# Attention's first slots reordered, and feed-forward rows turned by VectorE from a blocked layout in DRAM

## The chip, the cores and the metric

The kernel runs on the 8 cores of one Trainium2 chip. Each core works on 2 of the 16 sequences (4096 tokens) and no core waits for another. The metric is the device time of the slowest core in microseconds (us). In every row below the engines are PE (TensorE: matmuls and the transposes done as matmuls), DVE (VectorE), ACT (ScalarE), POOL (GpSimd) and SP (SyncE, which here only issues DMAs); each runs its own program in order and waits on semaphores.

## What is computed

`gla` is a gated linear attention with 16 heads of 64; the second layer picks, for each of 64 slots, the best token of every group of 16 (`perm`), sends it through a small network and scatters the result back.

```python
h = rmsnorm(x, g_attn)                       # x: 16 x 2048 x 1024
q, k = l2norm(h @ Wq), l2norm(h @ Wk); v = h @ Wv; alpha = sigmoid(h @ Wg)
S = alpha * S + k v^T;  o = S q              # per head, over time
x2 = x + o @ Wo
h2 = rmsnorm(x2, g_ffn)
a = x2 + (silu(h2 @ w1) * (h2 @ w2)) @ w3    # w1, w2: 1024 x 2736
y = layernorm(x + a)
logits = einsum('..btd,des->..btes', groups_of_16(y), controller) + tie
perm = logits == max(logits over a group)
sel = einsum('..btd,..btes->..besd', groups_of_16(y), perm)
inner = relu(einsum('..besd,desf->..besf', sel, f1) + bias)
out = layernorm(y + scatter(einsum('..besf,esfd->..besd', inner, f2), perm))
```

## The kernel before

**Tiling.** A row is a block of 128 tokens: 32 rows (`NS`) in 8 tiles of 4 rows (512 tokens). The hidden width of 2736 is cut into 22 chunks `mc` (21 of 128 and a rest).

**Phase A, attention** (functions `tensor_A`, `vector_A`, `scalar_A`, and the attention parts of the GpSimd and SyncE programs) runs in 37 slots. Slot s projects row s (G, Q, K as two head groups each, and V), runs the attention of row s-4 and the output projection of row s-5, and normalizes and transposes row s+4: `xsq` on ScalarE, `xnorm` on VectorE (L829), 8 transposes of 128x128 on TensorE (`xtr`, L311, into a PSUM bank), and an eviction `hevict` on VectorE (L834) that multiplies by the gain. Slots 0 to 3 only project, since no attention is due yet. Their V projections, 64 matmuls for tile 0, stand in one block at the end of slot 3. The weights arrive by SP's DMAs as 16 pieces of f32 (`WJOBS`), with the x rows 4 to 7 in between, and are cast to bf16 by VectorE, ScalarE and GpSimd (`VCASTS`, `SCASTS`, `GCASTS`). In each slot from 5 on, x2 of one row is formed by VectorE in two halves (`x2half`, L945), stored to `x2d`, and x2+x is stored to `xsd`. The tail slots 33 to 36 also run the first 11 of the feed-forward chunks of tile 0.

**Phase B, feed-forward**, goes by tiles. In the w12 phase (22 chunks) TensorE makes h2@w1 (L570) and h2@w2 (L576), ScalarE takes the silu of the one, and VectorE multiplies the two into `UB` (`umul`, L1034). TensorE runs at most about one chunk ahead of `umul`, as the PSUM banks are few. In the w3 phase (4 rows) TensorE does 44 matmuls a row (L648), VectorE adds the stored x2+x row (`XSL`, L1100) and applies the layer norm, and the row y is stored to `y1d`. During the w12 phase of tile t the rows of tile t+1 are prepared: an SP load `X2L<-x2d`, a square on ScalarE (`hsq`), `hinv` on GpSimd, `hnorm` on VectorE (L1008), 8 PE transposes (`h2transpose`, L542), and `h2evict` on VectorE (L1013). Each y row is transposed as well for the logits, by 8 PE transposes (`y1tr`, L591) and a copy on VectorE (`yevict`, L1038). In tiles 0 to 3 GpSimd issues, behind its four `hinv`, two DMAs that turn 4 MB of expert weights f1 and f2 into bf16 copies in DRAM (`f1d`, L1570, and `f2d`, L1574, 2 MB each): the staging.

**Phase C**, selection, experts and scatter, reads rows from `y1d` and works through rounds of 16 selections.

The order of all this is written out by hand in each engine's program. GpSimd's DMAs are on one queue (q0 in the profile) and SP's on another (q1); both are served by the same 16 DMA engines.

Of the kernel before, what the change touches and what calls it, by code (L numbers as in the profile page):

```python
# [15 lines left out]
DFF = 2736  # L16
# [32 lines left out]
def build_nc():  # L49
# [29 lines left out]
    def sb_in(stack):  # L79
# [74 lines left out]
    SL = [sbt("SL%d" % i, [128, TW], BF16) for i in range(2)]  # L154
# [65 lines left out]
        "v_pad s_bss g_bra g_br v_hn v_h2 p_h2 p_w1 p_w2 p_w3 s_silu v_u v_z v_bst v_bag g_rsa g_rs g_wt v_y1 "  # L220
        "p_y1t v_y1t p_lg v_lg v_gm v_pm p_pt v_pt "
# [77 lines left out]
    def tensor_A(e):  # L299
# [4 lines left out]
        def xtr(n):  # L304
            e.wait_ge(S["v_xn"] if n < NS else S["v_hn"], n % NS + 1)
            if n > 0:
                e.wait_ge(S["v_ht"], min(n, NS))
            if n > NS:
                e.wait_ge(S["v_h2"], n - NS)
            for kc in range(NKC):  # L310
                i = e.transpose(PTB[:, kc * 128:(kc + 1) * 128], XN[n % 2][:, kc * 128:(kc + 1) * 128],  # L311
                                CN["ident"][:, :])
            i.then_inc(S["p_x"] if n < NS else S["p_h2"], 1)
# [4 lines left out]
        for s in range(NSLOT):  # L318
# [11 lines left out]
            def fproj(bank, wt, m, h, done):  # L330
                if s < 4:
                    e.wait_ge(*wcast(m, h // 2))
# [5 lines left out]
            def vproj(bank, half, j=j):  # L338
                if s == 3 and j == 0:
                    e.wait_ge(*wcast("V", 2 * half))  # L340
                    e.wait_ge(*wcast("V", 2 * half + 1))
# [15 lines left out]
            def ktr(g):  # L357
                e.wait_ge(S["g_k"], 8 * mt + 4 * g + 4)
                if g == 0:
                    e.wait_ge(S["v_ht"], min(NS, s + 4))  # L360
                    if s > NS - 4:
                        e.wait_ge(S["v_h2"], min(4, s + 4 - NS))
# [1560 lines left out]
```

## Time and profile before

| | us |
|---|---|
| median of 3 runs | 2062.45 (2062.19 to 2066.25) |
| the profiled execution | 2065.52 |
| its span on core 5, the slowest | 2064.0 (cores 2053.6 to 2064.0) |
| PE busy | 1970.0 (95%) |
| DVE busy | 1156.1 (56%) |
| ACT busy | 837.2 (41%) |
| POOL busy | 560.8 (27%) |

The granted TensorE clock is 0.992 to 0.995 of full speed on every core. In time, on core 5: slots 0 to 3 end at 118.6, the attention slots run at 23 us each to about 770, the tail slots to about 852, the feed-forward to 1751 (about 76 us of w12 phase and 38 us of w3 phase for each full tile), and phase C to 2064. A timeline row gives the start, the length and the engine; the bracket at its end is how long the engine had been idle before, and what it had waited for.

### The profile page before, as it was taken

To read this page: it belongs to the slowest core of one execution; us is meant where nothing else is said; L and a number is where in the kernel's file an instruction comes from. 1 tells how busy PE (TensorE), PEld (TensorE's weight loads), DVE (VectorE), ACT (ScalarE), POOL (GpSimd) and SP (SyncE) were. 2 spreads that over 40 slices of the span, in tenths; PEclk is the share of its full clock that TensorE was granted. 3 is DMA by queue.
4 is the path that set the end of the run, shared out by engine and by line. 5 is a ranking of instruction groups with operands and counts; after the bars stand their busy time and mean duration, and the time that the engine had idled before them with its cause. 6 is when DMAs were issued, how large, how long until landed. Compare 5 with 4: busy or idle time off the path is not lost.

```text
span 2064.0 us, 43732 instructions; the slowest of 8 cores (2053.6 to 2064.0 us)
## 1 busy us (share of the span) xinstructions
PE 1970.0 (95%) x14624; PEld 952.6 (46%) x14624; DVE 1156.1 (56%) x2045; ACT 837.2 (41%) x1519; POOL 560.8 (27%) x743
## 2 busy tenths in 40 slices
PE   5799999999999998999999999999999999899998
PEld 2244444444444444444444444444444444784333
DVE  4757777777787885343333334243333323676776
ACT  4656666666666551202112020201102010786776
POOL 3524444344433332100100000000000001455664
PEclk9999999999999999999999999999999999999999
DMA  9545766745521237390623517000010106436533
GB/s 259 156 65 70 94 93 91 92 68 88 88 60 37 63 110 197 125 144 26 78 62 49 96 19 112 25 23 31 23 41 13 41 2 209 151 116 183 164 136 123
DMA packets 97750, 187.03 MB, mean 91 GB/s; under 512 B 17776, under 2 KB 45552, under 8 KB 95696
## 3 DMA queue, kind: packets, MB, share of 16 engines
q0 software_dynamic: 37504, 74.46, 24.4%
q1 hardware_dynamic: 60032, 109.79, 16.6%
q8 instruction: 126, 2.06, 0.4%
q14 instruction: 88, 0.72, 0.1%
HBM read 192.25 MB, written 75.86 MB: 130 GB/s over the span
## 4 chain that ended last, share of the span: by engine, by line
PE 78%; DVE 8%; issue 5%; DMA 4%; ACT 3%; SPq 1%; DVEq 0%; POOL 0%; ACTq 0%; POOLq 0%
PE PK L570 14%; PE PK L576 14%; PE PK L648 11%; PE PK L334 10%; PE PK L771 5%; PE PK L343 5%; PE PK L353 4%; PE PK L715 3%; PE PK L753 3%; DMA XSL<-xsd 3%; DVE BF L874 2%; PE PK L699 2%; DVE AM L906 1%; PE PK L395 1%; DVE SS L921 1%
## 5 line engine op out<-in xcount | busy, mean ns | idle before, releaser
L1377 ACT ACTIVATE SL<-PK 128x512 bf16<-128x512 f32 (+1 forms) x176 | 105.1, 597 | 762.9 <-PE PK L570 737.0
L1034 DVE TENSOR_TENSOR UB<-SL,PK 128x512 bf16<-128x512 bf16 x168 | 115.3, 686 | 387.7 <-PE PK L576 386.1
L570 PE MATMUL PK<-H,W 128*128 128x512 bf16 x1344 | 317.7, 379 | 0.4 <-issue 0.4
L576 PE MATMUL PK<-H,W 128*128 128x512 bf16 x1344 | 317.5, 379 | 0.0
L648 PE MATMUL PK<-W,UB 128*128 128x512 bf16 x1344 | 298.2, 379 | 3.1 <-DVE ZB L1100 3.1
L576 PEld LDWEIGHTS PK<-H,W 128*128 128x128 bf16 x1344 | 131.5, 98 | 158.6
L648 PEld LDWEIGHTS PK<-W,UB 128*128 128x128 bf16 x1344 | 128.4, 98 | 159.8 <-issue 10.9
L570 PEld LDWEIGHTS PK<-H,W 128*128 128x128 bf16 x1344 | 127.9, 98 | 147.0 <-issue 3.4
L1536 POOL TENSOR_TENSOR QT<-QR,EQ 128x512 bf16<-128x512 bf16 x64 | 75.8, 1184 | 407.6 <-ACT EQ L1295 407.6
L334 PE MATMUL PK<-HT,WQ 128*128 128x512 bf16 x512 | 121.9, 381 | 8.2 <-ACT UF L1241 6.0
L353 PE MATMUL PK<-WO,OT 128*128 128x512 bf16 x512 | 122.8, 383 | 0.7 <-ACT QR L1259 0.6
L343 PE MATMUL PK<-WV,HT 128*128 128x512 bf16 x512 | 122.4, 384 | 0.9 <-issue 0.5
L334 PE MATMUL PK<-HT,WG 128*128 128x512 bf16 x512 | 120.3, 390 | 2.2 <-DVE HT L834 1.6
L334 PE MATMUL PK<-HT,WK 128*128 128x512 bf16 x512 | 121.9, 381 | 0.0
L1100 DVE TENSOR_TENSOR ZB<-PK,XSL 128x512 f32<-128x512 f32 x64 | 44.2, 690 | 133.3 <-PE PK L648 82.6
L1404 ACT CAST SE<-PK 128x512 bf16<-128x512 f32 x160 | 84.3, 593 | 65.8 <-PE PK L715 63.4
L1449 POOL TENSOR_SCALAR stats<-stats 128x1 f32<-128x1 f32 x32 | 7.8, 243 | 371.3 <-ACT HN L1366 371.2
L1562 POOL TENSOR_SCALAR RS<-BAG 128x1 f32<-128x1 f32 x32 | 7.1, 221 | 371.0 <-DVE BAG L1111 371.0
L867 DVE TENSOR_SCALAR UF<-UF 128x512 f32<-128x512 f32 x64 | 38.7, 605 | 92.7 <-ACT UF L1241 92.2
L921 DVE TENSOR_TENSOR SS<-TS,EE 128x256 bf16<-128x256 f32 x128 | 79.8, 624 | 14.0 <-DVE TS L918 0.9
L906 DVE TENSOR_TENSOR AM<-PK,kmaskc 128x512 bf16<-128x512 f32 x128 | 82.0, 681 | 5.3 <-PE PK L378 5.3
L874 DVE TENSOR_TENSOR_SCAN BF<-UF 128x512 f32<-128x512 f32 x64 | 82.2, 1284 | 1.7 <-ACT UF L1245 1.5
(173 smaller groups left out, 3142.3 us busy)
## 6 DMA issues: line engine op xcount, KB each, us to landing
y<-OU SPq DMA_DIRECT2D x32, 512.0 KB, 3.4
w12d<-w POOLq DMA_DIRECT2D x10, 1024.0 KB, 16.3
W<-w12d POOLq DMA_DIRECT2D x5, 2048.0 KB, 11.7
x2d<-permreg SPq DMA_DIRECT2D x32, 256.0 KB, 2.1
xsd<-permreg SPq DMA_DIRECT2D x32, 256.0 KB, 2.5
XSL<-xsd SPq DMA_DIRECT2D x32, 256.0 KB, 3.0
f1d<-f POOLq DMA_DIRECT2D x4, 2048.0 KB, 24.3
f2d<-f POOLq DMA_DIRECT2D x4, 2048.0 KB, 43.4
```

Source lines behind the costliest of these rows:

```text
L334: i = e.matmul(bank[:, :], wt[:, kc, h * 128:(h + 1) * 128], ht[:, kc, :], start=(kc == 0), stop=(kc == NKC - 1))
L343: i = e.matmul(bank[:, :], ht[:, kc, j * 128:(j + 1) * 128], WV[:, kc, half * 512:(half + 1) * 512], start=(kc == 0), stop=(kc == NKC - 1))
L353: i = e.matmul(bank[:, :], OT[w % 2][:, kc, :], WO[:, kc, half * 512:(half + 1) * 512], start=(kc == 0), stop=(kc == NKC - 1))
L570: i = e.matmul(PK[b1][0:rows, :], W12[:, wslice(0, kc, mc)], H2[t % 2][:, kc, :], start=(kc == 0), stop=(kc == NKC - 1))
L576: i = e.matmul(PK[b2][0:rows, :], W12[:, wslice(1, kc, mc)], H2[t % 2][:, kc, :], start=(kc == 0), stop=(kc == NKC - 1))
L648: i = e.matmul(PZ[half][:, :], UB[:, kc, a * 128:(a + 1) * 128], W3[:, kc, half * 512:(half + 1) * 512], start=(kc == 0 and half == 0), st ...
L771: i = e.matmul(PK[6 + half][:, :], PX[p % 3][:, b, a * 128:(a + 1) * 128], IB[(p * 8 + b) % IBR][:, half * 512:(half + 1) * 512], start=(b ...
L874: e.tensor_tensor_scan(bf[:, :], UF[h % 2][:, :], UF[h % 2][:, :], 0.0, ALU.add, ALU.bypass).then_inc(S["v_scan"], 1)
L906: e.tensor_tensor(AM[g][hh][:, :, :], (PS0, PS1)[hh][:, :].rearrange("p (a n) -> p a n", n=128), CN["maskc"][:, :].rearrange("p n -> p () ...
L921: e.tensor_tensor(SS[g][(cc + 1) % 3][:, :, :], TS[g][:, :, :], EE[mt % 2][:, 2 * mj + c + 1, 4 * g:4 * g + 4].rearrange("p a -> p a ()") ...
L1034: e.tensor_tensor(UB[:, mc, :], SL[k % 2][:, :], PK[b2][:, :], ALU.mult).then_inc(S["v_u"], 1)
L1377: e.activation(SL[k % 2][0:rows, :], PK[w12bank(t, mc)[0]][0:rows, :], AF.Silu).then_inc(S["s_silu"], 1)
```

## The change

**Start.** The transposes of x rows 0 to 3 have a buffer and a PSUM bank each. The first G piece is cast in two halves. In slots 0 to 2 the G projection of the next slot is done at the end of the slot, in two spare banks. The eight V groups of tile 0 go one by one into slots 2 (three), 3 (three) and 4 (two). Three Q casts move from VectorE to ScalarE, and the x rows 4 to 7 are loaded one or more weight pieces later.

**h2.** The square, `hinv` and `hnorm` of h2 move for all 32 rows into the attention slots from 6 on. `hnorm` works in place on x2, ahead of `xnorm` on VectorE; the store to `x2d` follows it and so holds the normalized row. A row is read back by four DMAs, each to 32 partitions in pieces of 512 bytes, so that one VectorE transpose of 32x32 blocks over the whole row (and a multiply by the gain, `h2row`) gives the transposed layout. The feature order within a chunk is another one now, and w1, w2, the controller and the gain are laid out to match (`byrow`).

**y rows.** They are read back from `y1d` in the same way (`ypload`, four DMAs each) and transposed by VectorE (`yrowtr`) in chunks 1, 3, 5 and 7 of the next tile. All PE transposes of phase B are gone. The logits of the last tile are computed in round 1 of phase C.

**What moves with it.** GpSimd has no `hinv` in phase B, so the staging is issued at the top of tiles 0 to 3.

```diff
@@ feed-forward rows
-    def hnorm(e, n):
-        e.wait_ge(S["g_br"], n + 1)
-        if n >= 2:
-            e.wait_ge(S["p_h2"], n - 1)
-        e.tensor_scalar(HN[n % 2][:, :], X2L[n % 2][:, :], ST[:, 32 + n:33 + n], 32.0,
+    def hnorm(e, w):
+        e.wait_ge(S["g_br"], w + 1)
+        e.wait_ge(S["g_xs"], w + 1)
+        e.tensor_scalar(X2[w % 2], X2[w % 2], ST[:, 32 + w:33 + w], 32.0,
                         ALU.mult, ALU.mult).then_inc(S["v_hn"], 1)
+    def h2row(e, n):
+        e.wait_ge(S["d_x2l%d" % (n % 2)], 64 * (n // 2 + 1))
+        e.transpose(h2rows(n).rearrange("p k (q t) -> p q k t", t=32), hrow(n)[:, :]).then_inc(S["v_tr"], 1)
+        e.wait_ge(S["v_tr"], n + 1)
+        e.tensor_tensor(h2rows(n), h2rows(n), GF[:, :].rearrange("p c -> p c ()").broadcast_to([128, NKC, 128]),
                         ALU.mult).then_inc(S["v_h2"], 1)
+    def yrowtr(e, n):
+        e.wait_ge(S["d_xf%d" % (n % 2)], ypcount(n))
+        e.transpose(yrows(n).rearrange("p k (q t) -> p q k t", t=32), HN[n % 2][:, :]).then_inc(S["v_y1t"], 1)
@@ vector_A, each slot
+            if w > 0:
+                hnorm(e, w - 1)
             if s + 4 < NS:
                 xnorm(s + 4)
@@ vector_B
-                if t > 0 and mc == 3:
-                    yevict(e, 4 * t - 2)
-                if t > 0 and mc == 6:
-                    yevict(e, 4 * t - 1)
+                if t > 0 and mc in (1, 3, 5, 7):
+                    yrowtr(e, 4 * t - 4 + mc // 2)
                 if t + 1 < NT and mc in (15, 17, 19, 21):
-                    h2evict(e, 4 * (t + 1) + (mc - 15) // 2)
+                    h2row(e, 4 * (t + 1) + (mc - 15) // 2)
@@ the GpSimd program of phase B (the staging f1stage(t), f2stage(t) stands right behind)
-            if t + 1 < NT:
-                for i in range(4):
-                    hinv(e, 4 * (t + 1) + i)
@@ SP, loads of rows
+        def hload(n):
+            e.wait_ge(S["d_s2%d" % (n % 2)], 16 * (n // 2 + 1))
...
+            for g in range(4):
+                e.dma_start(out=prow(hrow(n), g), in_=drow(x2d, n, g)).then_inc(S["d_x2l%d" % (n % 2)], 16)
+        def ypload(n):
+            e.wait_ge(S["d_y1%d" % (n % 2)], 16 * (n // 2 + 1))
+            if n >= 2:
+                e.wait_ge(S["v_y1t"], n - 1)
+            for g in range(4):
+                e.dma_start(out=prow(HN[n % 2], g), in_=drow(y1d, n, g)).then_inc(S["d_xf%d" % (n % 2)], 16)
@@ SP, top of tile t
-                for i in range(2 if t == 0 else 0, 4):
-                    x2load(4 * (t + 1) + i)
+                for i in ((2, 3) if t == 0 else (0, 1)):
+                    hload(4 * (t + 1) + i)
             if t > 0:
+                ypload(4 * t - 2)
+                ypload(4 * t - 1)
                 e.wait_ge(S["v_pm"], t)
                 pmstore(t - 1)
+                if t + 1 < NT:
+                    hload(4 * (t + 1) + 2)
+                    hload(4 * (t + 1) + 3)
```

**TensorE at the start.** The V block of tile 0 (L343 before, L377 after), at the end of slot 3. Before:

```order
38 L334 MATMUL PK<-HT,WK 128x512 x8
39 L434 MATMUL PK<-SQ,kbdm 128x512
40 L311 MATMUL PK<-kident,XN 128x128 x8
41 L439 MATMUL PK<-SK,kbdm 128x512
42 L343 MATMUL PK<-WV,HT 128x512 x64
43 L368 MATMUL PK<-kident,KT 128x128 x4
44 L334 MATMUL PK<-HT,WG 128x512 x16
```

After, the end of slot 2 and the start of slot 3:

```order
29 L371 MATMUL PK<-HT,WG 128x512 x16
30 L377 MATMUL PK<-WV,HT 128x512 x8
31 L476 MATMUL PK<-SQ,kbdm 128x512
32 L377 MATMUL PK<-WV,HT 128x512 x8
33 L481 MATMUL PK<-SK,kbdm 128x512
34 L377 MATMUL PK<-WV,HT 128x512 x8
35 L371 MATMUL PK<-HT,WQ 128x512 x8
36 L377 MATMUL PK<-WV,HT 128x512 x8
```

The block of 64 has become groups of 8 that stand between other work, and the 16 G matmuls have moved ahead of the slot's end.

**VectorE in an attention slot.** From the last steps on Q and K (L897, L900) to the eviction of the row's transposes and the second half of x2 (L945 before, L963 after). Before:

```order
477 L897 SCALAR_TENSOR_TENSOR LQ<-LQ,BF 128x512
478 L900 SCALAR_TENSOR_TENSOR LK<-LK,BF 128x512
479 L829 TENSOR_SCALAR XN<-XP,stats 128x1024
480 L906 TENSOR_TENSOR AM<-PK,kmaskc 128x512 x2
```

After, with `hnorm` as the row of L1040:

```order
482 L917 SCALAR_TENSOR_TENSOR LQ<-LQ,BF 128x512
483 L920 SCALAR_TENSOR_TENSOR LK<-LK,BF 128x512
484 L1040 TENSOR_SCALAR permreg<-permreg,stats 128x1024
485 L849 TENSOR_SCALAR XN<-XP,stats 128x1024
486 L926 TENSOR_TENSOR AM<-PK,kmaskc 128x512 x2
```

One instruction is put ahead of `xnorm`, and all behind it follow in the old order.

**GpSimd in the feed-forward.** L1449 and L1451 are `hinv`, L1562 and L1564 (after: L1643, L1645) the inverse deviation of a y row in the w3 phase. Before, tile 1:

```order
350 L1449 TENSOR_SCALAR stats<-stats 128x1
351 L1451 TENSOR_TENSOR stats<-stats,kcols 128x1
352 L1449 TENSOR_SCALAR stats<-stats 128x1
353 L1451 TENSOR_TENSOR stats<-stats,kcols 128x1
354 L1570 DMA f1d<-f 1024x1x1024
355 L1574 DMA f2d<-f 1024x1x1024
356 L1562 TENSOR_SCALAR RS<-BAG 128x1
357 L1564 TENSOR_TENSOR RS<-RS,kcols 128x1
```

After, the same tile:

```order
401 L1643 TENSOR_SCALAR RS<-BAG 128x1
402 L1645 TENSOR_TENSOR RS<-RS,kcols 128x1
403 L1655 DMA f1d<-f 1024x1x1024
404 L1659 DMA f2d<-f 1024x1x1024
405 L1643 TENSOR_SCALAR RS<-BAG 128x1
406 L1645 TENSOR_TENSOR RS<-RS,kcols 128x1
```

The two staging DMAs stood behind the norms of chunks 12 to 19; they now follow at once on the last y row of tile 0.

**SP's queue at the top of tile 1.** The last y store of tile 0 and what is issued behind it. Before:

```order
112 L1800 DMA y1d<-Y 128x1024 [waits v_y1]
113 L1771 DMA XSL<-xsd 128x1024
114 L1754 DMA X2L<-x2d 128x1024 [waits v_hn] x4
115 L1775 DMA pmd<-permreg 8x8x256 [waits v_pm]
116 L1775 DMA pmd<-permreg 8x8x256
```

After:

```order
124 L1880 DMA y1d<-Y 128x1024 [waits v_y1]
125 L1846 DMA XSL<-xsd 128x1024
126 L1822 DMA X2L<-x2d 32x4x256 [waits d_s20,v_tr]
127 L1822 DMA X2L<-x2d 32x4x256 x3
128 L1822 DMA X2L<-x2d 32x4x256 [waits d_s21,v_tr]
129 L1822 DMA X2L<-x2d 32x4x256 x3
130 L1843 DMA HN<-y1d 32x4x256 [waits d_y10,v_y1t]
131 L1843 DMA HN<-y1d 32x4x256 x3
132 L1843 DMA HN<-y1d 32x4x256 [waits d_y11,v_y1t]
133 L1843 DMA HN<-y1d 32x4x256 x3
```

Four pieces stand for each row, and the loads of two y rows come behind those of two h2 rows.

## Rows read from the trace of the kernel before

**Rows 1.** The page's first part: engine, busy time, share, instructions.

```profile
PE 1970.0 (95%) x14624; PEld 952.6 (46%) x14624; DVE 1156.1 (56%) x2045; ACT 837.2 (41%) x1519; POOL 560.8 (27%) x743
```

**Rows 2.** Chain in time order (start, us, engine, line), and groups by line (busy, mean ns).

```profile
880.23 0.45 PE PK L542 x8
880.68 1.73 PE PK L570 x8
...
L542 PE MATMUL PK<-kident,HN 128*128 128x128 bf16 x224 | 17.1, 219 | 0.0
L591 PE MATMUL PK<-kident,Y 128*128 128x128 bf16 x256 | 19.5, 219 | 2.2 <-DVE H L1038 2.2
```

**Rows 3.** Timeline of PE: starts of slots 0 and 4, and the V block.

```profile
22.39 5.67 PE L334 MATMUL PK<-HT,WG 128*128 128x512 bf16 x16 [1.58 <-DVE HT L834]
...
101.53 5.30 PE L343 MATMUL PK<-WV,HT 128*128 128x512 bf16 x16
...
118.58 3.61 PE L334 MATMUL PK<-HT,WG 128*128 128x512 bf16 x16 [0.60 <-ACT VT L1306]
```

**Rows 4.** Windows: length; busy of PE, PEld, DVE, ACT, POOL (instructions); clock, DMA share, GB/s.

```profile
41.00:63.00 22.00, 15.19 (x60) 5.92 (x58) 13.03 (x21) 12.70 (x24) 12.32 (x10) 0.86 0.95 289
63.00:82.00 19.00, 12.82 (x61) 5.21 (x60) 14.69 (x22) 12.70 (x24) 10.60 (x9) 0.98 0.58 170
...
400.00:600.00 200.00, 195.47 (x1678) 95.14 (x1677) 156.20 (x315) 125.83 (x239) 80.54 (x85) 1.00 0.48 78
```

**Rows 5.** Timeline around `xnorm` in a middle slot, DVE and PE.

```profile
554.22 0.48 DVE L829 TENSOR_SCALAR XN<-XP,stats 128x1024 bf16<-128x1024 bf16 x1
554.62 1.28 DVE L906 TENSOR_TENSOR AM<-PK,kmaskc 128x512 bf16<-128x512 f32 x2
...
554.96 0.61 PE L311 MATMUL PK<-kident,XN 128*128 128x128 bf16 x8
```

**Rows 6.** Timeline of slot 29, DVE: eviction of an h2 row, then `x2half`.

```profile
720.56 1.21 DVE L820 TENSOR_TENSOR H<-PK,gfcol 128x1024 bf16<-128x1024 bf16 x1
721.70 0.67 DVE L945 TENSOR_TENSOR permreg<-permtm,PK 128x512 bf16<-128x512 bf16 x1
```

**Rows 7.** Group by line, DVE: `hnorm`, a whole row of 128x1024.

```profile
L1008 DVE TENSOR_SCALAR HN<-X2L,stats 128x1024 bf16<-128x1024 bf16 x28 | 13.4, 479 | 2.3 <-POOL stats L1451 2.3
```

**Rows 8.** Timelines at the top of tile 2, by engine.

```profile
1165.42 1.89 PE L570 MATMUL PK<-H,W 128*128 128x512 bf16 x8
...
1168.17 0.57 POOL L1564 TENSOR_TENSOR RS<-RS,kcols 128x1 f32<-128x1 f32 x1
...
1169.87 0.32 SPq L1800 DMA_DIRECT2D y1d<-Y  x1
...
1170.75 0.87 SPq L1754 DMA_DIRECT2D X2L<-x2d  x2
...
1186.93 0.69 DVE L1034 TENSOR_TENSOR UB<-SL,PK 128x512 bf16<-128x512 bf16 x1 [2.76 <-PE PK L576]
```

**Rows 9.** DMA queues from 1146 to 1154, under the staging: packets, MB, share.

```profile
q0 software_dynamic: 376, 0.77, 74.4%
q1 hardware_dynamic: 295, 0.54, 24.4%
```

**Rows 10.** The same from 784 to 800, under the load of w1 and w2.

```profile
q0 software_dynamic: 295, 4.31, 87.1%
q1 hardware_dynamic: 296, 0.54, 10.6%
```

**Rows 11.** DMA issues to landing, median us: the staging, XSL at 1139, X2L at 776.

```profile
f2d<-f POOLq DMA_DIRECT2D x4, 2048.0 KB, 43.4
...
XSL<-xsd SPq DMA_DIRECT2D x1, 256.0 KB, 14.6
...
X2L<-x2d SPq DMA_DIRECT2D x2, 256.0 KB, 18.1
```

**Rows 12.** DMA queue q0 from 804 to 806, packets nearly all under 512 bytes.

```profile
q0 software_dynamic: 666, 0.06, 99.9%
```

More of the change, by code:

```diff
@@ L336, in fproj, with vproj @@
                 i.then_inc(S[done], 1)
[L338 to L341, printed above, removed]
+            def vproj(bank, half, j=j, ht=ht):
                 for kc in range(NKC):
@@ L949, in vector_A @@
             ka, kb, kc_ = early(s)
+            if s < 4:
+                if s == 0:
+                    umin(0)
+                    umin(1)
+                scan(2 * s)
+                scan(2 * s + 1)
+                dqk(2 * s)
+                if s < 3:
+                    umin(2 * s + 2)
+                    umin(2 * s + 3)
+                if s > 0:
+                    hevict(s + 3)
+                dqk(2 * s + 1)
+                if s == 3:
+                    vcast("V", 3)
+                xnorm(s + 4)
+                if s == 3:
+                    hevict(7)
+                continue
             if gl:
@@ L1218, in scast @@
             e.wait_ge(sem, n)
-            e.copy(dst, src).then_inc(S["s_cw"], 1)
+            for c in ((slice(0, 128), slice(128, 256)) if (m, b) == ("G", 0) else (slice(0, 256),)):
+                e.copy(dst[:, :, c], src[:, :, c]).then_inc(S["s_cw"], 1)
         for n in range(4):
@@ L1305, in vcopy, with vfirst @@
                     allcast(e)
[L1306 to L1307 removed]
+                e.copy(VT[t % 2][:, j, half * 512:(half + 1) * 512], P1[:, :]).then_inc(S["s_v"], 1)
+            def vfirst(n):
+                e.wait_ge(S["p_v"], n + 1)
+                e.copy(VT[0][:, n % 4, n // 4 * 512:(n // 4 + 1) * 512], PK[vbank(n)][:, :]).then_inc(S["s_v"], 1)
             def ocopy(g):
@@ L1325, in scalar_A @@
                 sqk(2 * s)
+            if s > LAG_W and not pj:
+                x2sq(e, s - LAG_W - 1)
             ka, kb, kc_ = early(s)
@@ L1527, in gpsimd_A @@
                 wload(WO, "Wo", "d_wo", 0, 1024)
-                e.dma_start(out=CTL[:, :, :], in_=dW["ctl"].rearrange("(c p) e s -> p c (e s)", p=128)
-                            ).then_inc(S["d_wo"], 16)
+                for g in range(4):
+                    e.dma_start(out=CTL[g * 32:(g + 1) * 32, :, :],
+                                in_=byrow(dW["ctl"].rearrange("d e s -> d (e s)"))[g]).then_inc(S["d_wo"], 16)
             if s == NS - 3:
```

455 lines of the change are left out of this document (243 added, 212 removed).

## The prediction

> **What bounds the kernel now.** I read the page's engine totals first: TensorE is busy 95% of the span, VectorE 56% [rows 1]. So a microsecond counts where TensorE works without a gap, or where it waits. The chain of waits in the feed-forward is an unbroken row of TensorE entries: a group of 8 transposes holds it for 0.45 us and the next matmuls follow at once [rows 2]. At the start it is otherwise. TensorE is busy 15.2 of 22 us in slot 1 to 2 and 12.8 of 19 in the next, while ScalarE has 12.7 us of work and VectorE 13 to 14.7 [rows 4]; there a chain through three engines sets the pace. The third view is the queues: where GpSimd's large DMAs run, SP's small ones land late, 14.6 us for an XSL row and 18.1 us for two X2L rows, each of 256 KB [rows 11]. The change puts many more small packets into such a place, and on this the forecast turns.
>
> **PE transposes of the feed-forward.** 224/8 = 28 groups of L542 and 256/8 = 32 of L591 go [rows 2], at 0.45 us, all on the path: -27.0 us. One wait of 2.2 us on the copy of L1038 goes too [rows 2], but the last tile's logits are then made inside phase C: -1.
>
> **Start.** The V block and what follows it take from 101.53 to 118.58 [rows 3]. Six of the eight groups go into slots 2 and 3. They need 6 x 1.73 us (a group of 8 matmuls [rows 2]) = 10.4 us, and the two windows leave TensorE (22-15.2)+(19-12.8) = 13 us idle [rows 4]. Two groups stay on the path in slot 4: 3.5 us. That is 17.05-3.5 = 13.6 us if slots 0 to 3 keep their length. Earlier G halves may shorten them. Against it stand three Q casts and six V copies more on ScalarE, some 9 us on its 12.7 of a slot, whose idle time of 6 to 9 us a window covers only part. I take -12, from -4 (ScalarE's extra work fully on the path) to -18.
>
> **hnorm ahead of xnorm.** It takes 0.48 us, and the next instruction starts 0.40 after it [rows 5, 7]. TensorE's transposes of the same row start 0.26 us after `xnorm` ends (554.22+0.48 to 554.96 [rows 5]), and this gap is the same in some 19 of 24 slots looked at, so they wait for it. 22 slots (6 to 27) x 0.40 = +8.8; 0 if TensorE makes it up later in the slot. The square is one more pass of ScalarE in each slot, 1.2 us at most beside 200-126 = 74 us of its idle time in 200 us of middle slots [rows 4], and `hinv` is small: 0, at most 0.2 x 26 = 5.
>
> **Slots 28 to 31.** An eviction of 1.21 us ahead of the second half of x2 [rows 6] becomes a transpose and a multiply. No row shows a VectorE transpose. A pass over such a row takes between 0.48 (`hnorm`) and 1.21 us [rows 6, 7]; it moves 2-byte data in an awkward order, so I take 1.15, near the upper end, and h2row is 2.35. Of the 1.15 more, 0.25 is slack: +0.9 x 4 = +3.6 (0 to 5). In tiles 1 to 7 the same work lies under chunks of 3.45 us (1165.42 to 1186.93 holds six of them, with two transpose groups) in which VectorE has one 0.69 us multiply [rows 8]: 0. The Trainium skill, "VectorE: DVE Perf Modes", section "The three transpose paths", gives 311 ns for a 128x128 block by VectorE in 32x32 blocks. Eight of those would be an estimated 2.5 us, which would make this item about 9 and add some 4 in tile 0, where the PSUM banks leave less room; no row here shows which holds.
>
> **Loads in the tail slots and tile 0.** X2L rows 4 and 5 are issued under the w1/w2 load, where two 256 KB rows took 18.1 us [rows 11], and now have four times the packets; the x2d store comes later. The buffers they hold are needed some 30 us later. +2.5 (0 to 10). Rows 6 and 7 under the w3 load, and XSL rows 2 and 3 behind y loads: +2.5 (0 to 8). XSL waits in tiles 1 to 3, 3 us in all, go with the staging: -2.
>
> **The staging at the top of tiles 1 to 3.** This is the largest term. The trace shows how the 16 DMA engines share: with both queues busy, q0 sent 376 and q1 295 packets in 8 us with packets of 2 KB on both, and 295 and 296 in 16 us when q0's were of 15 KB and q1's of 2 KB [rows 9, 10]. It is about one for one by packets, whatever their size. Now the timetable, with T the first matmul of a tile (1165.42) [rows 8]:
> - The last y row's GpSimd step ends at T+3.3, and the two staging DMAs follow it. They took 43.4 us from issue to landing [rows 11] for 2 x 1024 packets, 128 for each engine: 0.32 us a turn. They hold the engines until about T+50.
> - SP issues the y store at T+4.5 and the first X2L row at T+5.3 [rows 8]. Behind the store stand XSL, two h2 rows and the first of two y rows. In packets: 128 + 128 of 2 KB, then 3 x 512 of 512 bytes, or 16 + 96 turns for each engine.
> - A turn is 0.32 us of staging and the small packet. Packets under 512 bytes took 2 x 16/666 = 0.05 us, those of 2 KB 0.244 x 8 x 16/295 = 0.11 us [rows 9, 12]; for 512 bytes I take 0.06. 16 x 0.43 + 96 x 0.38 = 43 us, from about T+7: landing at T+50, as the staging ends.
> - `yrowtr` of that row stands behind the sixth multiply, which starts at T+21.5 [rows 8]. One chunk of look-ahead less the multiply and the transpose leaves TensorE going to data at about T+27.5 at the latest.
> So TensorE stands for about 22 us in each of three tiles: +66. The second y row comes 32 turns later with the staging gone, and adds about nothing. The price lies between 12 a tile (turns of 0.27 us, some of the rows ahead sent before the staging is up) and 28 (turns of 0.43).
> The Trainium skill, "DMA: Bandwidth & Descriptors", section "Queues, rings and completion order", says that an engine serves the queues in turn by whole packets of 9 to 17 descriptors. Were each of the 14 DMAs up to that row one turn beside some ten of staging's, that is 14 x (3.2 + 0.5) = 52 us, an estimate, and about 9 a tile more than by the rows; it speaks against the change as they do.
>
> **Sum.** -27.0 - 1 - 12 + 8.8 + 3.6 + 2.5 + 2.5 - 2 + 66 = +41.4 us on the profiled execution of 2065.5 us, which lies 3.1 above the median: 2106.9, or **2104** against the median of 2062.45. Its own range is 2078 to 2128.
>
> **The rivals.**
> - *The loads arrive in time* (faster). If small packets are served by bytes, or several to a turn, 96 of them cost only their share: 24 turns of four, with the 16, take 6.9 + 24 x (0.32 + 0.24) = 20 us and end at T+27, just before T+27.5. Then the +66 is gone: 2104-66 = 2038, and 2025 if `hnorm` and slots 28 to 31 are covered too. For it: in single stretches q1 is well served, and nothing in the trace has 512-byte packets of q1 against the staging. Against it: equal counts at packets of 15 and 2 KB [rows 10], which is not a share by bytes. 0.24.
> - *Half of it.* The h2 rows get through before the staging is up, so that the y row has 32 to 60 turns, 12 to 22 us from T+9 (it may go only when chunk 1 is done), plus 7 us that the first packets of q1 waited: T+28 to T+38, or up to 10 a tile. 2038+10 x 3 = 2068, range 2058 to 2078. 0.10.
> - *Worse than forecast*: each turn at 0.43, the y rows' second load a wait of its own, a wait in tile 0 as well, transposes at 2.5 us. 2128 to 2150. 0.08.
> - *The start gives nothing*: pieces of K come one at a time on a full DMA (289 GB/s to 63 us [rows 4]) and ScalarE takes more work. It is +12 on any of the above, and inside the ranges; alone it decides no sign.
> That the change does not do what it says is not a case: the listings show the moved instructions.
>
> **Chances.** Forecast 0.58, in time 0.24, half 0.10, worse 0.08. A difference under 0.2% (4.1 us, 2058.3 to 2066.6) can hardly be told from none. Faster takes the in-time case with a little of the half one and of errors in the small terms: 0.27. Same gets 0.05, slower 0.68. To leave out no more than 2 in 10 the range must reach from inside the in-time case, 2036, to the top of the forecast, 2128.
>
> **What the profile after will show.** Right: in tiles 1 to 3, and in no other, a `yrowtr` at chunk 5 that waits for the DMA HN<-y1d some 20 us and a TensorE gap of the same length in each; HN loads that land after 40 us there and after a few us in tiles 4 to 7; PE L542 and L591 gone; slot 4 starting near 106; middle slots 0.4 us longer. Wrong: HN loads of under 19 us in tiles 1 to 3, tiles of the same length throughout and a total near 2038. The forecast also falls if VectorE's transposes take 3 us or more, which would show as waits in all tiles and not in three.

## The result, and the profile after

| | before | changed |
|---|---|---|
| median, us | 2062.59 | 2142.34 (2140.40 to 2162.14) |
| profiled execution, us | 2065.52 | 2140.40 |
| its span, core 5 in both | 2064.0 | 2138.5 |
| PE busy | 1970.0 (95%) | 1962.3 (92%) |

The ratio is 1.040, with a 95% interval of 1.0375 to 1.0424: slower, as forecast, but by 80 us where 41 were forecast, and above the range's upper end of 2128. TensorE is busy 8 us less and idle 82 us more. In some executions one die is granted a lower clock and takes longer: the ratios leave these out, experiment three's single time is that of its undisturbed execution, and the medians of experiments six to eight hold two such of six.

The first part of the page of the changed kernel, which answers to [rows 1], and the last two lines of its queue part:

```profile
PE 1962.3 (92%) x14112; PEld 927.0 (43%) x14112; DVE 1235.5 (58%) x2073; ACT 845.7 (40%) x1523; POOL 592.7 (28%) x789
...
q0 software_dynamic: 38224, 74.46, 23.0%
q1 hardware_dynamic: 92336, 118.19, 18.0%
```

The waits of TensorE over the span (what waits, for whom: us in all, times, longest):

```profile
PE PK L631 <- DVE UB L1066: 56.2, 3, 20.3
PE PK L481 <- ACT LQ L1307: 20.5, 19, 4.2
PE PK L345 <- DVE WV L849: 14.4, 3, 12.0
PE PK L345 <- DVE XN L849: 12.1, 22, 0.9
...
PE PK L377 <- DVE WV L843: 4.6, 1, 4.6
PE PK L450 <- DVE AM L926: 4.0, 1, 4.0
```

Three waits take 56 us: one in each of tiles 1, 2 and 3, of 20.3, 18.7 and 17.2 us. The timelines of VectorE and TensorE in tile 1, which starts at T = 965.31, show one of them:

```profile
986.37 0.69 DVE L1066 TENSOR_TENSOR UB<-SLR,PK 128x512 bf16<-128x512 bf16 x1 [2.76 <-PE PK L631]
1013.16 1.25 DVE L1070 STREAM_TRANSPOSE H<-HN 128x1024 bf16<-128x1024 bf16 x1 [26.10 <-DMA HN<-y1d]
...
1015.12 3.36 PE L631 MATMUL PK<-H,W 128*128 128x512 bf16 x8 [20.29 <-DVE UB L1066]
...
1021.14 1.89 PE L631 MATMUL PK<-H,W 128*128 128x512 bf16 x8
```

The sixth multiply is over at T+21.8. The transpose behind it waits 26.1 us for a y row that lands at T+47.8, and TensorE, which still had 7.8 us of work when that multiply ended, stands for 20.3.

The gap costs more than its length. These are the same stretches in windows (length; busy of PE, PEld, DVE, ACT, POOL; granted clock, DMA share, GB/s), for tile 1 and then for tile 2:

```profile
965.31:994.80 29.49, 29.49 (x137) 13.23 (x135) 9.09 (x12) 4.78 (x8) 2.45 (x4) 1.00 0.78 104
994.80:1015.10 20.30, 0.03 (x1) 0.01 (x1) 1.94 (x3) 0.03 (x1) 0.00 (x0) 0.57 0.85 134
1015.10:1020.00 4.90, 4.88 (x19) 1.72 (x20) 2.31 (x3) 0.57 (x1) 0.00 (x0) 0.69 0.00 0
...
1149.06:1154.00 4.94, 4.94 (x16) 1.55 (x16) 2.28 (x3) 0.54 (x1) 0.00 (x0) 0.50 0.00 0
```

TensorE works at the full clock until it stands; in the gap the granted clock falls, and behind it the first 8 matmuls take 3.36 us and not 1.89 (3.57 in tiles 2 and 3, at 0.50 of full speed, the lower of the two levels, 1.2 GHz). Tiles 1 to 3 are 63.3 us longer than 3 x 113.6; the gaps are 56.2 of these and the slow matmuls behind them the other 7.1.

The queues from 985 to 1005, in the middle of it (packets, MB, share):

```profile
q0 software_dynamic: 998, 2.01, 84.0%
q1 hardware_dynamic: 999, 0.46, 13.6%
```

998 packets of the staging and 999 of SP's in 20 us, though the ones have 2 KB and the others under 512 bytes on average: one for one, and not by bytes. It ends with the staging. From 1009 to 1012, as the staging runs out, q0 sends 131 packets and q1 880:

```profile
q1 hardware_dynamic: 880, 0.40, 49.3%
q0 software_dynamic: 131, 0.24, 41.8%
```

The second staging DMA is issued at 970.22 and lands 42.4 us later, at T+47.3; the y row's transpose starts at T+47.8. In tiles 2 and 3 the transpose starts 0.5 us after that landing too.

Where the 74.5 us of the span come from, on core 5, from TensorE's timeline. Sum forecast and measured, by stretch (each is the difference of its length after and before):

| stretch | before | after | measured | forecast |
|---|---|---|---|---|
| to slot 5 | 140.1 | 140.1 | 0.0 | -12 |
| slots 5 to 27 | 535.2 | 548.1 | +12.9 | +8.8 |
| slots 28 to 30 | 70.9 | 75.2 | +4.3 | +2.7 |
| slot 31 to the last output projection | 92.4 | 99.0 | +6.6 | +3.4 |
| from there to tile 1 | 90.7 | 103.0 | +12.3 | -0.2 |
| tiles 1 to 3 | 354.5 | 404.1 | +49.7 | +53.2 |
| tiles 4 to 7 | 466.8 | 454.8 | -12.0 | -12.6 |
| phase C | 313.4 | 314.3 | +0.9 | -1.9 |

(The forecast's -27 for the 60 groups of transposes is spread as they lay: 6 in tile 0, 8 in each of tiles 1 to 6, 4 in tile 7, 2 behind it. Tiles 1 to 3 hold 66 - 10.8 - 2, and slot 31 has one of the four parts of 0.9.) Tiles 4 to 7 take 113.6 us each where they took 117.2: the saving came exactly as reckoned.

### The profile page after: what moved, and what is told of

Same layout as the page of the kernel before. It is cut to its first block, busy times and chain, and to the rows that moved or that the text cites. A ratio compares the mean times of both kernels' runs of the same rounds, so it can differ in the third digit from the quotient of the medians.

```text
span 2138.5 us, 42856 instructions; the slowest of 8 cores (2111.1 to 2138.5 us)
## 1 busy us (share of the span) xinstructions
PE 1962.3 (92%) x14112; PEld 927.0 (43%) x14112; DVE 1235.5 (58%) x2073; ACT 845.7 (40%) x1523; POOL 592.7 (28%) x789
## 3 DMA queue, kind: packets, MB, share of 16 engines
q1 hardware_dynamic: 92336, 118.19, 18.0%
## 4 chain that ended last, share of the span: by engine, by line
PE 65%; DVE 12%; issue 8%; DMA 5%; SPq 4%; ACT 4%; DVEq 1%; POOL 1%; ACTq 0%; POOLq 0%
PE PK L685 12%; PE PK L631 12%; PE PK L625 11%; PE PK L371 7%; PE PK L803 5%; PE PK L377 3%; DVE BF L894 3%; PE PK L785 3%; SPq L1843 3%; PE PK L749 3%; PE PK L395 3%; DMA HN<-y1d 2%; DVE AM L926 2%; PE PK L733 2%; DVE SS L941 1%
## 5 line engine op out<-in xcount | busy, mean ns | idle before, releaser
L1448 ACT ACTIVATE SLR<-PK 128x512 bf16<-128x512 f32 (+1 forms) x176 | 105.0, 597 | 833.7 <-PE PK L625 741.0
L631 PE MATMUL PK<-H,W 128*128 128x512 bf16 x1344 | 323.1, 384 | 56.2 <-DVE UB L1066 56.2
L625 PE MATMUL PK<-H,W 128*128 128x512 bf16 x1344 | 319.5, 381 | 0.2 <-issue 0.2
L1066 DVE TENSOR_TENSOR UB<-SLR,PK 128x512 bf16<-128x512 bf16 x168 | 114.9, 685 | 321.9 <-PE PK L631 317.8
L1643 POOL TENSOR_SCALAR RS<-BAG 128x1 f32<-128x1 f32 x32 | 7.1, 221 | 824.8 <-DVE BAG L1140 824.8
L371 PE MATMUL PK<-HT,WQ 128*128 128x512 bf16 x512 | 126.2, 391 | 4.7 <-ACT KR L1289 2.5
L377 PE MATMUL PK<-WV,HT 128*128 128x512 bf16 x512 | 124.1, 386 | 5.0 <-DVE WV L843 4.6
L941 DVE TENSOR_TENSOR SS<-TS,EE 128x256 bf16<-128x256 f32 x128 | 92.0, 718 | 14.0 <-DVE TS L938 0.9
L1070 DVE STREAM_TRANSPOSE H<-HN 128x1024 bf16<-128x1024 bf16 x32 | 39.6, 1237 | 76.9 <-DMA HN<-y1d 76.9
L749 PE MATMUL PK<-PB,YR 128*128 128x128 bf16 x1024 | 69.8, 222 | 14.6 <-DVE SE L1170 8.2
```

The source lines that it names most:

```text
L371: i = e.matmul(bank[:, :], wt[:, kc, h * 128:(h + 1) * 128], ht[:, kc, :], start=(kc == 0), stop=(kc == NKC - 1))
L377: i = e.matmul(bank[:, :], ht[:, kc, j * 128:(j + 1) * 128], WV[:, kc, half * 512:(half + 1) * 512], start=(kc == 0), stop=(kc == NKC - 1))
L625: i = e.matmul(PK[b1][0:rows, :], W12[:, wslice(0, kc, mc)], H2[t % 2][:, kc, :], start=(kc == 0), stop=(kc == NKC - 1))
L631: i = e.matmul(PK[b2][0:rows, :], W12[:, wslice(1, kc, mc)], H2[t % 2][:, kc, :], start=(kc == 0), stop=(kc == NKC - 1))
L749: i = e.matmul(PK[(0, 2, 6)[n % 3] + kc // 4][:, (kc % 4) * 128:(kc % 4 + 1) * 128], YR[:, tt, kc * 128:(kc + 1) * 128], PB[n % 4][:, :, : ...
L941: e.tensor_tensor(SS[g][(cc + 1) % 3][:, :, :], TS[g][:, :, :], EE[mt % 2][:, 2 * mj + c + 1, 4 * g:4 * g + 4].rearrange("p a -> p a ()") ...
```

## The experiments

The kernel before, run beside each experiment, took some 2066 us there and not 2062.6, so that a difference in total from the changed kernel is good to about 5 us; the lengths of slots and tiles are read from the traces. Each diff is cut to its main lines, and is against the changed kernel where nothing else is said.

**One: the staging held back.** Only GpSimd's program differs from the changed kernel.

```diff
             if t < 4:
+                e.wait_ge(S["p_w1"], t * FC + 8)
                 f1stage(t)
```

> The changed kernel, with the staging of tile t held back until chunk 8 of its w12 phase (one wait more on GpSimd); nothing else differs. Theory (the two queues share each DMA engine one for one by packets, so that the y rows of tiles 1 to 3 wait for the staging): the y rows land within 5 us, the gaps of 20.3, 20 and 16 us on TensorE at chunk 7 vanish, and the tiles 1 to 3, from 135.6, 135.1 and 133.5 us, come to 113.6 to 116. In tile 0 the waits of 11.7 and 8.1 us for X2L shrink to under 4 each, since only the w3 load is beside them. In all 60 to 72 us less: 2070 to 2082. Rival 1 (the pieces of 512 bytes are slow by themselves, under any load): the y rows still take over 19 us and the tiles stay over 125; 2120 to 2142. Rival 2 (the staging only moves its collision to the h2 rows of chunks 15 to 21): tiles of 120 to 130.

Measured: 2079.45 us median, 63 less than the changed kernel; ratio to before 1.006 (1.0043 to 1.0078). All tiles from 1 to 7 take 113.6 us (the last 113.8), and the first y row's transpose in tile 1 waits for nothing (timeline of VectorE, then the queue and the landings from 970 to 986, when nothing runs beside SP's loads):

```profile
986.32 1.24 DVE L1070 STREAM_TRANSPOSE H<-HN 128x1024 bf16<-128x1024 bf16 x1
...
q1 hardware_dynamic: 2592, 1.57, 34.1%
X2L<-x2d SPq DMA_DIRECT2D x8, 64.0 KB, 2.7
HN<-y1d SPq DMA_DIRECT2D x8, 64.0 KB, 2.0
```

So the pieces of 512 bytes are not slow by themselves: 18 DMAs go through in a few us each. The count of 2592 holds what the prediction had not counted. The data of one store, one XSL row and four rows in pieces are 2 x 128 + 4 x 512 = 2304 packets. The other 288 are 18 x 16: each DMA brings one more packet to each of the 16 engines. A row in four pieces is thus 4 x (128+16) = 576 packets and not 512, and a plain row 144. The whole queue agrees: q1 has 92336-60032 = 32304 packets more than before, and 32 h2 rows x (576-144) + 32 y rows x 576 are 32256; the other 48 are the gain, now brought by 4 DMAs and not 1. On GpSimd's queue 45 DMAs more (the weights in pieces) made 720 packets more, again 16 each. In tile 0 nothing changed: chunk 8 lies before the w3 load there, so the staging followed that load as before. The expectation for tile 0 missed for that reason.

**Two: pieces of 2 KB.** The same number of DMAs and bytes, a quarter of the data packets:

```diff
-                e.dma_start(out=prow(HN[n % 2], g), in_=drow(y1d, n, g)).then_inc(S["d_xf%d" % (n % 2)], 16)
+                e.dma_start(out=HN[n % 2][g * 32:(g + 1) * 32, :], in_=y1d[n * 128 + g * 32:n * 128 + (g + 1) * 32, :]).then_inc(S["d_xf%d" % (n % 2)], 16)
```

and the same in `hload`. The rows then lie otherwise in the buffer, so the transposes give a wrong layout and the output differs; instructions and bytes are the same.

> The changed kernel with as many DMAs for each h2 and y row and the same bytes, but whole rows of 2 KB for each of the 32 partitions in place of four pieces of 512 bytes: 128 packets a row and not 512. The transposed layout is then another one, so the values differ and the work in time does not. Staging at the top of the tile as before. Theory by packets: 16 + 16 + 8 = 40 turns of 0.43 us stand ahead of the first y row's end, T+7+17 = T+24, before the T+27.5 at which TensorE would stop: tiles 1 to 3 at 113.6 to 118, 55 to 65 us less in all. Rival, by DMA (each DMA, or a packet made of a DMA's descriptors, has one turn): as many DMAs, so the gaps of 16 to 20 us stay within 3 us. Rival, by bytes: as many bytes, the gaps stay too.

Measured, in one run: 2095.23 us, 47 less; tiles 1 to 3 take 125.0, 122.2 and 121.1. Neither number came: the tiles are 11.4, 8.6 and 7.5 us longer than 113.6, where 0 to 4 or some 20 was expected (in tile 1 TensorE stands 8.1 and 1.5 us, the rest is the clock). With the completion packets the working comes closer. Ahead of the end of the first y row stand 2 x 144 and 3 x 4 x (32+16) = 864 packets, 54 turns for each engine and not 40. The queues from 967 to 987 show the same sharing, and VectorE's timeline the landing of the two y rows (tile 1 starts at 953.3):

```profile
q0 software_dynamic: 841, 1.69, 72.4%
q1 hardware_dynamic: 834, 1.27, 30.0%
...
988.90 1.25 DVE L1070 STREAM_TRANSPOSE H<-HN 128x1024 bf16<-128x1024 bf16 x1 [13.89 <-DMA HN<-y1d]
994.39 1.25 DVE L1070 STREAM_TRANSPOSE H<-HN 128x1024 bf16<-128x1024 bf16 x1 [3.08 <-DMA HN<-y1d]
```

20 us for 834 packets are 0.38 us a turn; 54 turns take 21 us. SP's queue moves none of these before 966, T+13, 6 us after the store was issued; why the first ones wait was not tried. That gives T+34, against T+35.6 seen. The second y row is 12 turns more, 4.6 us, against 5.5. A rule by DMAs would have left the gap at 16 to 20 us, and so would one by bytes.

**Three: the y rows first.**

```diff
-                for i in ((2, 3) if t == 0 else (0, 1)):
+                for i in ((2, 3) if t == 0 else ()):
                     hload(4 * (t + 1) + i)
             if t > 0:
                 ypload(4 * t - 2)
                 ypload(4 * t - 1)
+                if t + 1 < NT:
+                    hload(4 * (t + 1))
+                    hload(4 * (t + 1) + 1)
```

> The changed kernel with SP's order at the top of tiles 1 to 7 turned round: the two y rows first, then the two h2 rows. Theory by packets: the first y row is issued at T+9 (behind the transpose in chunk 1), waits some 7 us for its first packet and takes 32 turns of 0.38 us: T+28, a gap of 0 to 1 us. The second follows at T+40 against T+34.4: 6 us. The h2 rows land by T+55, when they are needed. Tiles 1 to 3 at 119 to 122 us, 40 to 47 us less in all. Rival, by DMA: 4 turns of 3.7 us a row, T+31 and T+46: tiles at 125 to 128, 20 to 30 us less. Rival, the staging holds SP's packets back until it is over, whatever stands in the queue: tiles stay at 133 to 136.

Measured: 2123.83 us, 18.5 less. Tiles 1 to 3 take 132.5, 129.5 and 126.2 us. VectorE in tile 1 (start at 964.2):

```profile
997.78 1.25 DVE L1070 STREAM_TRANSPOSE H<-HN 128x1024 bf16<-128x1024 bf16 x1 [11.80 <-DMA HN<-y1d]
1010.79 1.25 DVE L1070 STREAM_TRANSPOSE H<-HN 128x1024 bf16<-128x1024 bf16 x1 [10.59 <-DMA HN<-y1d]
```

The first row lands at T+33.6, 14 us sooner than in the changed kernel, the second 13.0 us later. The order counts, then. By turns it reads so: the first row has 288 + 576 = 864 packets to its end, the very number of the second experiment with far fewer DMAs (6 and not 14), and lands within 2 us of it in the tile. The second needs 36 turns, 13 us, or 0.36 each. My expectation left out the store and XSL ahead of the row and the completion packets, and was short by 6 us for each row. Its rival, turns by DMA with T+31 and T+46, lay nearer to this result than the theory did; it is the second experiment, with the same count of DMAs as the changed kernel and the row 12 us sooner, that speaks against it. That the staging holds all of SP's packets back until it is over is excluded by both: the rows landed while it ran. In tile 1 TensorE stands 6.0 and 9.0 us; the other 3.9 of the 18.9 us that the tile loses are matmuls at the lower clock. That the rows in front save only 18 us shows that order alone does not help: the time is in the number of turns.

**Four: `hnorm` at the end of the slot.**

```diff
-            if w > 0:
+            if w > 0 and s >= NS - 4:
                 hnorm(e, w - 1)
...
             if pj:
                 dqk(2 * s + 1)
+            if w > 0 and s < NS - 4:
+                hnorm(e, w - 1)
```

> The changed kernel with hnorm at the end of VectorE's slot (behind the last step on Q and K) in slots 6 to 27 in place of ahead of xnorm. Theory: xnorm was what TensorE waited for, and hnorm's 0.48 us ahead of it made the slot longer by 0.4 to 0.6 us: slots 6 to 27, 525.6 us in all (from 512.7), come back to 513 to 516, and the whole is 9 to 13 us shorter: 2128 to 2132. Rival 1 (the slot is longer by the square on ScalarE or by hinv on GpSimd, which holds VectorE up): slots stay at 23.7 us or more, total within 3 us of 2140. Rival 2 (VectorE's slot is full): the 0.48 us comes back in another wait and the gain is under 5 us.

Measured: 2123.82 us, 18.5 less. The slots 6 to 27 take 507.4 us on core 3, where the changed kernel takes 526.3 and the one before 510.9. More than the whole cost came back. The waits of TensorE for `xnorm` from 163 to 670 us, in the changed kernel and then in this one:

```profile
PE PK L345 <- DVE XN L849: 11.8, 21, 0.9
```

```profile
PE PK L345 <- DVE XN L849: 2.5, 6, 0.5
```

Before it was 1.9 us in 5 waits. So 0.48 us of work ahead of `xnorm` cost 0.56 us in each of 21 waits. The slots give back 0.86 us each; the waits explain 9.3 of the 18.9 us, and what the rest was is not shown.

**Five: the last V cast earlier.**

```diff
+                if s == 3:
+                    vcast("V", 3)
                 dqk(2 * s + 1)
-                if s == 3:
-                    vcast("V", 3)
```

> The changed kernel with VectorE's cast of the last V piece in slot 3 ahead of its last step on Q and K, not behind it. In the changed kernel TensorE waits 4.55 us for this cast at 103 us, after 4.2 us for LQ. Theory: the start's expected gain of 12 us went to such waits on casts and on ScalarE; the wait of 4.55 us goes, slot 4's G starts at 110 to 111 us in place of 114.8, and all later times move with it: 3 to 5 us less in all. Rival (the chain through ScalarE's LQ, which the cast would then hold up, is what counts): slot 4 starts within 1.5 us of 114.8.

In the changed kernel the end of slot 3 reads so on TensorE, then VectorE, then a step of VectorE in slot 3 beside the same step in slot 2, and GpSimd at that time:

```profile
102.87 0.38 PE L481 MATMUL PK<-SK,kbdm 128*128 128x512 bf16 x1 [4.19 <-ACT LQ L1307]
107.80 3.57 PE L377 MATMUL PK<-WV,HT 128*128 128x512 bf16 x8 [4.55 <-DVE WV L843]
...
105.38 2.17 DVE L843 CAST WV<-FS 128x2048 bf16<-128x2048 f32 x1
...
77.14 0.69 DVE L910 SCALAR_TENSOR_TENSOR BF<-BF,R 128x512 f32<-128x512 f32 x1
89.10 3.06 DVE L910 SCALAR_TENSOR_TENSOR BF<-BF,R 128x512 f32<-128x512 f32 x1
...
89.69 1.91 POOL L1547 CAST WV<-FS 128x2048 bf16<-128x2048 f32 x1
```

With the early cast the V group follows the first of these at once:

```profile
100.96 0.38 PE L481 MATMUL PK<-SK,kbdm 128*128 128x512 bf16 x1 [4.19 <-ACT LQ L1307]
101.29 1.36 PE L377 MATMUL PK<-WV,HT 128*128 128x512 bf16 x3
```

The wait of 4.55 us is gone; that of 4.19 for ScalarE's LQ stays. The start differs from core to core, so it has to be read on all eight. Slot 5 starts at 138.2 to 140.1 us before (139.2 on average), at 132.8 to 140.1 in the changed kernel (135.8), and at 130.8 to 133.5 with the early cast (132.0); in the next run, with the same start, at 131.7 to 134.7. Slot 4, expected at 110 to 111 us, starts at 107.9 and 107.0 on cores 6 and 5. The cast is thus worth about 4 us of start on the average core and 5 to 8 on core 5, which was the last in the changed kernel. But the total, one run, is 2140.65 us, no less than the changed kernel's: on the slowest core, 6, TensorE stands 24.0 us in tile 1, and 18.1 on that core in the changed kernel. The wait for the staging took the gain back; why it was longer is not shown.

**Six: the three edits together** (one, four and five).

> The changed kernel with the three: the staging from chunk 8 on, hnorm at the end of the slot in slots 6 to 27, the early cast of the last V piece. Theory (the costs lie in different phases and add): 2142 less 63 less 18 less 4, that is 2055 to 2061 us, from 0.2% faster to the same as before. Rival (a phase gives back what another gained, say the earlier end of attention meets the w3 load): over 2065.

Measured: 2058.06 us, ratio to before 0.9956 (0.9941 to 0.9970). The costs lie in different phases and add. On core 5 again, slots 6 to 27 take 507.5 us against 525.6 in the changed kernel and 512.7 before.

**Seven: GpSimd's inverse roots moved**, against experiment six.

```diff
             if s == NS:
+                hinv(e, s - LAG_W - 1)
...
-        hinv(e, NS - 1)
...
+        e.wait_ge(S["g_xs"], NS)
         w3v = w3d[0:21 * 128, :].rearrange("(k p) d -> p k d", p=128)
...
         e.dma_start(out=W3[64:64 + DFT, 21, 512:1024], in_=w3d[DFW:DFF, 512:1024]).then_inc(S["d_w3"], 16)
+        hinv(e, NS - 1)
```

> The same three, and on GpSimd the inverse root for h2 in slot 32 ahead of the loads of w1 and w2, and that of row 31 behind the w3 load (with a wait for the last addition to xsd, which reads a buffer that w3 overwrites). Theory for the tail slots: a 4 us wait of TensorE in slot 33 came from hnorm waiting 4.8 us for GpSimd, which was issuing 12 loads; it goes. For tile 0: the w3 load starts 2 to 3 us earlier, so the two X2L rows that waited 11.7 and 8.1 us under it wait 3 to 6 us less. 2047 to 2054 us. Rival (the X2L rows of tile 0 are late because their buffers come free late, whatever the load does): tile 0 unchanged and 2051 to 2058.

What it aims at, in the changed kernel's tail slots: VectorE and TensorE.

```profile
802.09 0.49 DVE L1040 TENSOR_SCALAR permreg<-permreg,stats 128x1024 bf16<-128x1024 bf16 x1 [4.83 <-POOL stats L1519]
...
804.03 0.64 PE L450 MATMUL PK<-AM,VT 128*64 128x128 bf16 x8 [4.03 <-DVE AM L926]
```

GpSimd was issuing the loads of w1 and w2 and the eight small ones of their rest, and `hnorm` waited for the root behind them. Measured: 2054.22 us, 0.9931 (0.9914 to 0.9949). The wait of TensorE for AM is gone from the list of the tail slots. Tile 0 did not improve: its X2L rows waited 22.6 us in all, where 3 to 6 less than the 19.8 of the changed kernel had been expected.

**Eight: no staging in tile 0**, against experiment seven.

```diff
-            if t < 4:
+            if 1 <= t < 5:
                 e.wait_ge(S["p_w1"], t * FC + 8)
-                f1stage(t)
-                f2stage(t)
+                f1stage(t - 1)
+                f2stage(t - 1)
```

> The kernel of the run before (all four edits), with the four stagings at chunk 8 of tiles 1 to 4 in place of tiles 0 to 3: in tile 0, whose chunk 8 lies before the w3 load, the staging had followed that load at once. Theory by packets: the two X2L rows of tile 0, which waited 14.9 and 7.7 us under the load of w3 and the staging, now have only the w3 load beside them; from the last output projection to tile 1 takes 92 to 98 us in place of 105.8, and the whole 2042 to 2048 us. Tile 4 stays at 113.6. Rival (the w3 load alone makes them late): 103 us or more, 2052 to 2056.

In the changed kernel VectorE stood twice in tile 0, GpSimd having issued the staging behind the w3 load before SP could issue the two rows:

```profile
919.06 1.25 DVE L1045 STREAM_TRANSPOSE H<-X2L 128x1024 bf16<-128x1024 bf16 x1 [11.70 <-DMA X2L<-x2d]
931.71 1.25 DVE L1045 STREAM_TRANSPOSE H<-X2L 128x1024 bf16<-128x1024 bf16 x1 [8.05 <-DMA X2L<-x2d]
...
884.56 0.92 POOL L1655 DMA_DIRECT2D f1d<-f  x1
...
895.87 7.96 SPq L1822 DMA_DIRECT2D X2L<-x2d  x8
```

Here the four rows of tile 0 are turned without a wait of that kind (timeline of VectorE, and the groups of transposes over the span):

```profile
880.33 1.24 DVE L1047 STREAM_TRANSPOSE H<-X2L 128x1024 bf16<-128x1024 bf16 x1
887.00 1.25 DVE L1047 STREAM_TRANSPOSE H<-X2L 128x1024 bf16<-128x1024 bf16 x1
...
L1072 DVE STREAM_TRANSPOSE H<-HN 128x1024 bf16<-128x1024 bf16 x32 | 39.6, 1237 | 4.6 <-DMA HN<-y1d 4.6
L1047 DVE STREAM_TRANSPOSE H<-X2L 128x1024 bf16<-128x1024 bf16 x28 | 34.7, 1240 | 0.2
```

Measured: 2039.83 us, ratio to before 0.9869 (0.9846 to 0.9893): faster than both kernels, by 1.3% and by some 100 us, and 14 us less than experiment seven. From the last output projection to tile 1 it takes 87.1 us on its slowest core, against 105.8 on that of the run before; on the average of the eight cores 16 us were won. 92 to 98 was expected. From 850 us to tile 1 TensorE waits for nothing, so the w3 load alone costs nothing.

## Why the prediction was right and wrong

The result lies 38 us above the forecast of 2104 and 14 above its range. On core 5's span it is 33 us; the other 5 come from the 3.1 us taken off for the profiled execution of before, where that of the changed kernel lies 1.9 us below its median. Two terms of the sum failed by 12 us each, the start ("I take -12") and tile 0 ("Rows 6 and 7 under the w3 load ... +2.5"), and one cost was put at nothing without a reason: that TensorE works at a lower clock behind a long gap.

**The largest term, +66 for the staging: right in its mechanism, and in its size partly by luck.** The forecast had TensorE standing 22 us in each of tiles 1 to 3 behind a y row that lands "at T+50, as the staging ends". It landed at T+47.8, half a us after the staging. TensorE stood 20.3, 18.7 and 17.2 us, 10 us less than forecast in the three; the lower clock behind the gaps, which no term held, gave 7.1 back, so that the sum came to 63.3. Experiment one shows the staging to be the cause, two and three that turns are counted in packets. The number of turns did not set the landing in the changed kernel, as the working had it. To the row's end there were 126 turns and not 112, as the completion packet of each DMA was not seen, and of SP's packets only 103 turns (1649) went from 976 to 1009 beside the staging, at 0.32 us each; the rest followed within 4 us once the staging ran out. Of the Trainium skill's rule ("DMA: Bandwidth & Descriptors", section "Queues, rings and completion order", an engine serves the queues in turn by packets of 9 to 17 descriptors) the serving in turn agrees; experiments two and three, with 14 and 6 DMAs ahead and the same 864 entries, land within 2 us, and what counts here is the profile's packet.

**The PE transposes**: right, 0.45 us each; 113.6 is 117.2 less eight of them.

**The start** failed as a step: "I take -12". It gave nothing on core 5, and 3.4 us on the average of the eight cores (0 to 7); slot 4 starts at 114.8 on core 5 and not near 106. The prediction put six V groups into TensorE's idle time and kept the length of slots 0 to 3. Its two windows of 13 us idle were slots 1 and 2, though the groups go into slots 2 and 3, where TensorE is busy 13.03 of 19.20 and 14.04 of 19.14 us, 11.3 idle for the groups' 10.4. The early G halves did their part: the first Q projections of slots 1 and 2 begin at 43.4 and 62.3 us, before at 49.5 and 68.4, 6 us sooner. But that of slot 3 begins at 86.2 against 87.5: with three V groups between them the two are 23.8 us apart and not 19.1, nearly the groups' 5.2 us more. The idle time was there on average, not where the groups stand, and a chain runs through them: TensorE also waited 2.2 us for the last Q cast, which had moved to ScalarE, 4.2 for LQ and 4.55 for the last V cast. In the second of these last two waits and behind it the granted clock is 0.50 from 105 to 110 us and 0.64 from 110 to 115, and the V group takes 3.57 us and not 1.89. Slot 4 takes 3.8 us more for its two groups. Taking away the last of these waits, with the clock behind it, gave 5.4 us back on core 5. This is the prediction's rival "the start gives nothing", priced at +12; its reason, ScalarE's extra work and the casts, is what the waits show in part.

**`hnorm` ahead of `xnorm`**: right in kind, +8.8 reckoned, +12.9 measured. The 22 waits are there, of 0.55 us each (12.1 us). Moving it away gave 18 us and not 13: the slots are then shorter than before the change, by 3.5 us on core 3 and by 5.2 on core 5 (experiment six). What made them so was not separated.

**Slots 28 to 31**: +0.9 a slot reckoned, +4.3 measured in three of them, or 1.4 a slot, and the transpose of a row takes 1.24 us, against 1.15 taken. The Trainium skill's figure ("VectorE: DVE Perf Modes", section "The three transpose paths", 311 ns for 128x128) would have made it 2.5 us, an estimate; the measured 1237 ns for 128x1024 decides.

**Tail slots and tile 0** were forecast at +2.5 each in loads, "2.5 (0 to 8)" for the second. The tail from slot 31 on cost 6.6 where 3.4 was reckoned, and tile 0 with the 2.7 saved in transposes 12.3. Two things were missed. `hinv` of row 26 was thought small, but it stood behind twelve DMA issues on GpSimd (4 us). And in tile 0 the staging was not counted as a neighbour of X2L rows 6 and 7, though it is issued right behind the w3 load: the same mechanism as in tiles 1 to 3, one tile earlier. TensorE waits 10.8 us there, and the lower clock behind the waits is most of the other 4 (two w3 groups of 21 matmuls take 7.18 and 6.38 us, where one takes 4.71 at full clock). Experiment eight took it away, 14 to 16 us. With these, the start and `hnorm`, the 33 us on the span are accounted for: 12 + 4.1 + 1.6 + 3.2 + 12.5, less 3.5 in tiles 1 to 3, plus 3.4 in the last tiles and phase C.

**The rivals.** The result lies in the range of "worse than forecast" (2128 to 2150, 0.08), but of its four reasons only one came, the wait in tile 0: turns were not longer, the second y row had no wait of its own, and the transposes took 1.24 us. "The loads arrive in time" was worth 2038 us and did not happen. That experiment eight came to 2039.83 does not bear out that number, as it holds three other edits. With only its two collisions taken away the change would take, by an estimate from experiments one and eight, 2079 less 14 or about 2065 us, the time of the kernel before beside them; the 1.3% below it need the later `hnorm`, the earlier V cast and the moved inverse root as well.

## What to carry to other kernels

When a bulk copy on one queue runs beside small loads on another, reckon the small loads in packets: each gets one turn per packet of the bulk copy, whatever its size, and each DMA adds one packet on each engine. Cutting a 256 KB row into four DMAs of 512-byte pieces made 576 packets of 144, and 36 turns of 0.36 to 0.38 us are 13 us; with no bulk copy beside them the same pieces land in 2.0 to 2.7 us. In tiles 1 to 3 the wait ended with the bulk copy, and what was left of the row's packets went within 4 us. A long wait of TensorE costs also the slow matmuls behind it, here 1.6 to 2.8 us for each gap of 17 to 20. And where an edit takes work out of an engine's program, look what moves up in it: here two DMAs that nobody had touched went 60 us forward and cost most of the loss, and one more wait in GpSimd's program brought it back.

## What the runs showed of the hardware that was not expected

- Each DMA shows 16 packets beside its data: 2592 packets for 18 DMAs with 2304 pieces on SP's queue, 720 packets for 45 DMAs of GpSimd.
- The sharing of the engines between two queues by packets is near exact also at 2 KB against 512 bytes and less: 998 to 999 in 20 us.
- In a gap of 20.3 us the granted clock is 0.57, and behind one of 18.7 it is 0.50 for the next 4.9 us of work.
- A VectorE step of 0.69 us took 3.06 us while GpSimd cast 1 MB of weights beside it (both rows stand under experiment five). How much of the start went to this was not tried apart.
